# The end of a recommendation network's kernel: two MLP steps moved behind the last tile, the last chunk's activations split over two engines

## The chip, the core and the metric

The kernel runs on one core of a Trainium2 chip. TensorE (PE) multiplies matrices, VectorE (DVE) and ScalarE (ACT) work elementwise and read the PSUM banks that PE writes, GpSimd (POOL) adds in SBUF and starts indirect gathers, and SyncE (SP) starts most of the other DMAs. The metric is the device time of one execution in microseconds. Before the change the median of three runs is 669.56 us (668.85, 669.56 and 675.18).

## The reference, cut to what matters

512 rows (`b`) each gather 39 embeddings (`f`) of 16 numbers (`d`). Three cross layers follow, then a three-step MLP with 400, 512 and 256 inputs:

```python
x0 = xk = e                                   # [512, 39, 16]
for W in (f0, f1, f2):                        # [39*39 or 128*39, 128]
    z = einsum('bfd,bgd->bfgd', x0, xk).reshape(b, f*g, d)
    cur = einsum('bpd,pm->bmd', z, W)         # [512, 128, 16]
    outs.append(cur); xk = cur
z = sum(concatenate(outs, axis=1), axis=-1)   # [512, 384]
h = concatenate([z, dense_ctx], axis=1)       # [512, 400]
h = maximum(h @ W_top1 + b_top1, 0)           # [512, 512]
h = maximum(h @ W_top2 + b_top2, 0)           # [512, 256]
y = h @ W_top3                                # [512, 1]
```

## The kernel before

The order of every engine's work is written out by hand, with semaphores between the engines; nothing is scheduled automatically. The 512 rows are cut into 4 chunks of 128 (`c`, 0 to 3), 16 groups of 32 and 64 tiles of 8 rows (`T`, 0 to 63; `tt = T % 16` counts within a chunk). One tile is 8 rows x 16 positions = 128 partitions.

A tile runs through four engines. PE (`tile`, L491) multiplies it with the layer-2 weights: ten pieces `q` of up to 512 columns, three products each (L511 to L513, high and low parts of the numbers), into a ring of five PSUM banks `ybank`. ACT scales six of the ten pieces (L701) into `prod`, DVE scales and adds the other four (L907) and adds ACT's (L913). POOL folds the sum of a tile to `x2` (L364 to L371), except for the last tile, where DVE does it (`fold_last`, L920 to L929). PE then forms the tile's product `gram` of `x2` with the embeddings (`gram_product`, L487), and ACT copies it out of the bank `gbank` (`gram_out`, L686).

Layer 3 of a chunk needs the `gram` of its 16 tiles. It is 39 products (`layer3`, L559) into the bank `aux`; ACT copies the result as `s3` (L740) and the sum of layer 2 as `sum2` (L737). MLP 1 adds four terms into one bank, 4 x 128 columns wide: `sum1` (L566), `dense` (L572), `sum2` (L578) and `s3` (L579). ACT applies bias and Relu in four pieces (L746, `h1`). MLP 2 is 8 products (L586) and two activations (L753, `h2`). MLP 3 is two products (L593) and a copy into `y` (L759). A matrix product in plain fp32 shows as two records in the trace.

All of this for chunk `c-1` stands in the tiles of chunk `c`, one piece per tile, just ahead of that tile's last layer-2 piece (`slot`, L517): layer 3 in `tt` 1 to 8, MLP 1 in 9 to 11, MLP 2 in `tt` 12 (`MLP2_IN`), MLP 3 in `tt` 13 (`MLP3_IN`). So MLP 2 and 3 of chunk 2 stand in tiles 60 and 61. They share the bank `aux`; the semaphores `aux_full` and `aux_drained` count its uses, four a chunk (`l3_use` to `mlp3_use`).

Chunk 3 has no tiles behind it. Its layer 3 and MLP run in `finish` (L608 on PE, L772 on ACT), one after another: MLP 1's `sum1` and `dense` into `l1bank`, one product that only keeps PE at work (`keep_busy`, L599), the last `gram`, layer 3, the rest of MLP 1, MLP 2, MLP 3, and the DMA of `y`.

## Time and profile before

| what | number |
|---|---|
| median of three runs | 669.56 us |
| the profiled execution, its own time | 673.81 us |
| its span from first to last instruction | 672.0 us |
| PE busy | 648.4 us (96%) |
| DVE busy | 523.7 us (78%) |
| ACT busy | 490.3 us (73%) |
| POOL busy | 434.3 us (65%) |

The profile is of one execution. Its time is 1.81 us longer than its span, which leaves out what lies ahead of the first and behind the last instruction, and 4.25 us longer than the median. A busy PE is an average over stages: in the last 20 us the engines take turns.

### The profile page before, as it was taken

To read this page: it belongs to the slowest core of one execution; us is meant where nothing else is said; L and a number is where in the kernel's file an instruction comes from. 1 tells how busy PE (TensorE), PEld (TensorE's weight loads), DVE (VectorE), ACT (ScalarE), POOL (GpSimd) and SP (SyncE) were. 2 spreads that over 40 slices of the span, in tenths; PEclk is the share of its full clock that TensorE was granted. 3 is DMA by queue.
4 is the path that set the end of the run, shared out by engine and by line. 5 is a ranking of instruction groups with operands and counts; after the bars stand their busy time and mean duration, and the time that the engine had idled before them with its cause. 6 is when DMAs were issued, how large, how long until landed. Compare 5 with 4: busy or idle time off the path is not lost.

```text
span 672.0 us, 10949 instructions
## 1 busy us (share of the span) xinstructions
PE 648.4 (96%) x2900; PEld 497.3 (74%) x2900; DVE 523.7 (78%) x1327; ACT 490.3 (73%) x1677; POOL 434.3 (65%) x420
## 2 busy tenths in 40 slices
PE   4995999999999999999999999999999999999997
PEld 1673677777777778778777877777777787777876
DVE  3696789897886888887897888878796887887770
ACT  1582778787886777777887768778787777878871
POOL 7775796978876676765778676667768662442210
PEclk9896999999999999999999999999999999999999
DMA  4643229241414050230404123040411303000000
GB/s 116 151 131 100 73 62 284 63 119 21 124 14 132 3 139 5 46 99 13 133 2 121 24 58 88 13 133 3 112 34 34 111 14 129 1 6 1 2 0 1
DMA packets 64908, 45.64 MB, mean 68 GB/s; under 512 B 36437, under 2 KB 47647, under 8 KB 64846
## 3 DMA queue, kind: packets, MB, share of 16 engines
q1 hardware_dynamic: 54335, 40.25, 21.6%
q0 software_dynamic: 5120, 1.32, 2.0%
q10 hardware_dynamic: 5391, 3.37, 1.8%
q8 instruction: 23, 0.38, 0.2%
q14 instruction: 39, 0.32, 0.1%
HBM read 38.47 MB, written 5.22 MB: 65 GB/s over the span
## 4 chain that ended last, share of the span: by engine, by line
PE 93%; DVE 3%; ACT 2%; DMA 1%; issue 1%; ACTq 0%; DVEq 0%
PE ybank L511 21%; PE ybank L513 21%; PE ybank L512 21%; PE l1bank L470 13%; PE gbank L487 6%; PE aux L559 5%; PE gbank L599 1%; ACT prod L701 1%; PE aux L586 1%; DVE pairs L861 1%; PE gbank L416 1%; PE l1bank L441 1%; DVE scaled L907 1%; DMA prod<-in_w1b 1%; DVE added L913 0%
## 5 line engine op out<-in xcount | busy, mean ns | idle before, releaser
L701 ACT ACTIVATE prod<-ybank,x0pos 128x128 f32<-128x128 f32 x1536 | 416.6, 384 | 67.9 <-PE ybank L513 41.4
L511 PE MATMUL ybank<-w2h,x1h 128*128 128x512 f32 (+1 forms) x640 | 262.9, 411 | 1.8 <-DVE x1l L840 1.1
L907 DVE SCALAR_TENSOR_TENSOR scaled<-ybank,x0pos,scaled 128x128 f32<-128x128 f32 x704 | 199.1, 343 | 81.5 <-PE ybank L513 80.9
L513 PE MATMUL ybank<-w2h,x1l 128*128 128x512 f32 (+1 forms) x640 | 247.2, 386 | 0.0
L512 PE MATMUL ybank<-w2l,x1h 128*128 128x512 f32 (+1 forms) x640 | 246.8, 386 | 0.0
L345 POOL DMA_INDIRECT rows<-in_table,row_ids x150 | 171.6, 1144 | 38.8 <-issue 33.4
L364 POOL TENSOR_TENSOR both<-scaled,added 128x512 f32<-128x512 f32 x63 | 82.2, 1304 | 159.2 <-DVE added L913 158.9
L913 DVE TENSOR_TENSOR added<-prod,added 128x512 f32<-128x512 f32 x192 | 142.8, 744 | 7.1 <-ACT prod L701 5.8
L511 PEld LDWEIGHTS ybank<-w2h,x1h 128*128 128x128 f32 x640 | 120.6, 189 | 31.8 <-DVE scaled L907 4.0
L512 PEld LDWEIGHTS ybank<-w2l,x1h 128*128 128x128 f32 x640 | 120.6, 188 | 25.6 <-issue 0.2
L513 PEld LDWEIGHTS ybank<-w2h,x1l 128*128 128x128 f32 x640 | 120.4, 188 | 23.3
L470 PE MATMUL l1bank<-pairs,w 117*128 117x512 f32 (+1 forms) x210 | 100.6, 597 | 6.9 <-DVE pairs L861 6.9
L356 POOL TENSOR_TENSOR pairs<-pairs,factor 117x512 f32<-117x512 f32 (+1 forms) x60 | 87.8, 1476 | 0.0
L907 DVE SCALAR_TENSOR_TENSOR scaled<-ybank,x0pos,prod 128x128 f32<-128x128 f32 x256 | 71.9, 343 | 20.1 <-ACT prod L701 12.3
L686 ACT COPY gram<-gbank 128x320 f32<-128x320 f32 x64 | 47.4, 740 | 26.5 <-PE gbank L487 26.5
L470 PEld LDWEIGHTS l1bank<-pairs,w 117*128 117x128 f32 (+1 forms) x210 | 39.7, 190 | 35.6 <-issue 25.9
L913 DVE TENSOR_TENSOR added<-prod 128x512 f32<-128x512 f32 x64 | 64.9, 1014 | 0.3 <-issue 0.3
L366 POOL TENSOR_TENSOR both<-both 128x256 f32<-128x256 f32 x63 | 47.5, 753 | 4.9
L559 PEld LDWEIGHTS aux<-gram,w 128*128 128x128 f32 x312 | 38.7, 192 | 12.8 <-issue 11.5
L487 PE MATMUL gbank<-x0diag,x 128*128 128x320 f32 x128 | 47.7, 454 | 0.5 <-DVE x L929 0.5
L559 PE MATMUL aux<-gram,w 128*128 128x128 f32 x312 | 39.0, 275 | 0.8 <-ACT gram L686 0.8
L371 POOL TENSOR_TENSOR x<-both 128x128 f32<-128x128 f32 x63 | 34.7, 551 | 4.9
(76 smaller groups left out, 244.6 us busy)
## 6 DMA issues: line engine op xcount, KB each, us to landing
pairs<-x0t SPq DMA_DIRECT2D x90, 234.0 KB
x0t<-x0per SPq DMA_DIRECT2D x45, 78.0 KB
factor<-x0t SPq DMA_DIRECT2D x45, 78.0 KB
gram<-in_f ACTq DMA_DIRECT2D x3, 832.0 KB, 7.2
rows<-in_table,row_ids POOLq DMA_INDIRECT x150
pairs<-x0t SPq DMA_DIRECT2D x15, 156.0 KB
x0diag<-x0pos SPq DMA_DIRECT2D x120, 10.0 KB
bounce<-rows SPq DMA_DIRECT2D x15, 80.0 KB, 1.6
```

What stands on the lines that cost most here:

```text
L345: nc.gpsimd.indirect_dma_start(rows[:, p, k, :], None, t["table"], bass.IndirectOffsetOnAxis(ap=row_ids[:, at:at + 1].bitcast(u32), axis=0 ...
L356: nc.gpsimd.tensor_tensor(pairs[0:n, p, k, :], pairs[0:n, p, k, :], factor[0:n, p, :], ALU.mult).then_inc(ppairs_ready, 1)
L364: nc.gpsimd.tensor_tensor(both[:], scaled[:, slot, :], added[:, slot, :], ALU.add).then_inc(joined, 1)
L470: last = nc.tensor.matmul(l1bank[:], w1[0:n, k, :], pairs[0:n, p, k, :], start=(k == 0), stop=(k == NK - 1))
L487: nc.tensor.matmul(gbank[:, 0:TB * FP], x2[:, i, :], x0diag[:, group % 2, i, :, :].rearrange("p r f -> p (r f)"), start=True, stop=True).t ...
L511: nc.tensor.matmul(out, x1h[:, p, pos], high, start=True, stop=False)
L512: nc.tensor.matmul(out, x1h[:, p, pos], low, start=False, stop=False)
L513: nc.tensor.matmul(out, x1l[:, p, pos], high, start=False, stop=True).then_inc(y_ready, 1)
L559: last = nc.tensor.matmul(out, w3[:, f, :], right, start=(f == 0), stop=(f == F0 - 1))
L701: done = nc.scalar.activation(prod[:, n % PRODS, j * M:(j + 1) * M], ybank[q % RING][:, j * M:(j + 1) * M], ACT.Copy, scale=x0pos[:, p, i, ...
L907: last = nc.vector.scalar_tensor_tensor(out=scaled[:, slot, cols], in0=ybank[q % RING][:, cols], scalar=x0pos[:, p, i, f:f + 1], in1=start ...
L913: last = nc.vector.tensor_tensor(added[:, slot, :], terms[0], terms[1] if len(terms) > 1 else added[:, slot, :], ALU.add)
```

## The change

MLP 2 and 3 of chunk 2 leave tiles 60 and 61 and stand in `finish`: MLP 2 between MLP 1's `sum1` and `dense` of chunk 3, where DVE folds the last tile, and MLP 3 behind the last `gram` product. `keep_busy(1)` goes. MLP 1 of chunk 3 is cut in halves in two banks (`l1bank` and `ybank0`), its `sum2` products stand ahead of its `s3` products, and ACT activates the first half of `h1` while DVE activates the second. MLP 2 of chunk 3 also goes into two banks (`ybank1`, `ybank2`), in the order of its inputs, and each engine activates one. New semaphores carry the waits; `l3_use` of the last chunk is one lower, since two of chunk 2's uses of `aux` are now in another place and one of them in another bank.

```diff
--- before.py
+++ after.py
@@ -99,8 +99,9 @@
 
 def l3_use(c):
-    return c * 4
+    return c * 4 - (c == NCH - 1)
 
 
 def mlp1_use(c):
@@ -108,11 +109,11 @@
 
 
 def mlp2_use(c):
-    return c * 4 + 2 - (c == NCH - 1)
+    return c * 4 + 2
 
 
 def mlp3_use(c):
-    return c * 4 + 3 - (c == NCH - 1)
+    return c * 4 + 3
 
 
 def build(nc, t):
@@ -203,10 +204,16 @@
         x2_ready, x0p_full = sem("x2_ready"), sem("x0p_full")
         gram_ready, gram_drained = sem("gram_ready"), sem("gram_drained")
         aux_full, aux_drained = sem("aux_full"), sem("aux_drained")
-        mlp1_full, mlp1_drained = sem("mlp1_full"), sem("mlp1_drained")
+        sum2_ready = sem("sum2_ready")
+        end_mlp1_full, end_h1_ready = sem("end_mlp1_full"), [sem("end_h1_ready0"), sem("end_h1_ready1")]
+        end_mlp2_full, end_h2_ready = sem("end_mlp2_full"), [sem("end_h2_ready0"), sem("end_h2_ready1")]
+        end_mlp3_full, end_y_ready = sem("end_mlp3_full"), sem("end_y_ready")
         out_done = sem("out_done")
         CONSTS = 6
         w2_cut = [F0 * n // W2_PIECES for n in range(W2_PIECES + 1)]
+
+
+        end_mlp1, end_mlp2, end_mlp3 = (l1bank, ybank[0]), (ybank[1], ybank[2]), (ybank[3], gbank)
 
         block = ctx.enter_context(nc.Block())
@@ -321,7 +328,7 @@
                 diagonal(group)
                 if group + 2 < NGROUPS:
                     spread(group + 2)
-            sp.wait_ge(aux_drained, mlp3_use(NCH - 1) + 1)
+            sp.wait_ge(end_y_ready, 2)
             sp.dma_start(t["out"].rearrange("b o -> o b"), y[:]).then_inc(out_done, 16)
             sp.wait_ge(out_done, 16)
@@ -533,9 +540,9 @@
                         mlp1_dense(c - 1, aux)
                     if tt == MLP1_REST_IN:
                         mlp1_rest(c - 1, aux).then_inc(aux_full, 1)
-                    if tt == MLP2_IN:
+                    if tt == MLP2_IN and c < NCH - 1:
                         mlp2(c - 1)
-                    if tt == MLP3_IN:
+                    if tt == MLP3_IN and c < NCH - 1:
                         mlp3(c - 1)
                 if T in X0P_IN:
                     pe.wait_ge(gram_drained, T - 1)
@@ -605,19 +612,60 @@
             keep_busy(6)
             unit0()
 
+            def end_mlp1_half(c, h, k, left, right, start, stop):
+
+                for i in range(2):
+                    cols = slice((2 * h + i) * 128, (2 * h + i + 1) * 128)
+                    last = nc.tensor.matmul(end_mlp1[h][:, i * CH:(i + 1) * CH], left[:, cols] if k is None else left[:, k, cols],
+                                            right, start=start and i == 0, stop=stop and i == 1)
+                return last
+
+            def end_sums(c):
+                for h in range(2):
+                    end_mlp1_half(c, h, 0, wt1, sum1[:, c, :], True, False)
+
+            def end_dense(c):
+                for h in range(2):
+                    end_mlp1_half(c, h, None, wt1d, denseT[:, c * CH:(c + 1) * CH], False, False)
+
+            def end_rest(c):
+                pe.wait_ge(sum2_ready, c + 1)
+                for h in range(2):
+                    end_mlp1_half(c, h, 1, wt1, sum2[:], False, False)
+                pe.wait_ge(aux_drained, l3_use(c) + 1)
+                for h in range(2):
+                    end_mlp1_half(c, h, 2, wt1, s3[:], False, True).then_inc(end_mlp1_full, 1)
+
+            def end_mlp3_of(bank):
+                for k in range(2):
+                    last = nc.tensor.matmul(bank[0:1, 0:CH], wt3[:, k:k + 1], h2[:, k, :], start=(k == 0), stop=(k == 1))
+                last.then_inc(end_mlp3_full, 1)
+
             def finish(c):
+
                 pe.wait_ge(l1_drained, after_group(NGROUPS - 1))
-                mlp1_sum1(c, l1bank)
-                mlp1_dense(c, l1bank)
+                pe.wait_ge(prod_ready, NCH * TPC * NA + ACT_Q.index(RING) + 1)
+                end_sums(c)
+                mlp2(c - 1)
+                end_dense(c)
                 pe.wait_ge(gram_drained, NCH * TPC - 1)
-                keep_busy(1)
                 gram_product(NCH * TPC - 1)
+
+                pe.wait_ge(aux_drained, mlp2_use(c - 1) + 1)
+                end_mlp3_of(end_mlp3[0])
                 layer3(c, range(F0))
-                pe.wait_ge(aux_drained, l3_use(c) + 1)
-                mlp1_rest(c, l1bank).then_inc(mlp1_full, 1)
-                pe.wait_ge(mlp1_drained, 1)
-                mlp2(c)
-                mlp3(c)
+                end_rest(c)
+                for k in range(4):
+                    if k % 2 == 0:
+                        pe.wait_ge(end_h1_ready[k // 2], 1)
+                    for i in range(2):
+                        last = nc.tensor.matmul(end_mlp2[i][:, 0:CH], wt2[:, k, i * 128:(i + 1) * 128],
+                                                h1[:, k, :], start=(k == 0), stop=(k == 3))
+                        if k == 3:
+                            last.then_inc(end_mlp2_full, 1)
+                pe.wait_ge(end_h2_ready[0], 1)
+                pe.wait_ge(end_h2_ready[1], 1)
+                end_mlp3_of(end_mlp3[1])
 
             for T in range(NCH * TPC):
                 if T == TPC:
@@ -717,10 +765,10 @@
                     if tt == L3_LAST:
                         layer3(c - 1)
                     if tt == MLP1_REST_IN:
-                        mlp1(c - 1, aux, aux_full, mlp1_use(c - 1) + 1, aux_drained)
-                    if tt == MLP2_IN:
+                        mlp1(c - 1)
+                    if tt == MLP2_IN and c < NCH - 1:
                         mlp2(c - 1)
-                    if tt == MLP3_IN:
+                    if tt == MLP3_IN and c < NCH - 1:
                         mlp3(c - 1)
                 if T > 0:
                     act.wait_ge(gram_ready, T)
@@ -734,18 +782,19 @@
                 act.wait_ge(gram_drained, (c + 1) * TPC)
                 for at in range(0, CH, half):
                     first = (c * CH + at) % GR
-                    nc.scalar.copy(sum2[:, at:at + half], gram[:, F0, first:first + half])
+                    last = nc.scalar.copy(sum2[:, at:at + half], gram[:, F0, first:first + half])
+                last.then_inc(sum2_ready, 1)
                 act.wait_ge(aux_full, l3_use(c) + 1)
                 for at in range(0, CH, half):
                     last = nc.scalar.copy(s3[:, at:at + half], aux[:, CH - half - at:CH - at])
                 last.then_inc(aux_drained, 1)
 
-            def mlp1(c, bank, full, count, drained):
-                act.wait_ge(full, count)
+            def mlp1(c):
+                act.wait_ge(aux_full, mlp1_use(c) + 1)
                 for i in range(4):
-                    last = nc.scalar.activation(h1[:, i, :], bank[:, i * CH:(i + 1) * CH], ACT.Relu,
+                    last = nc.scalar.activation(h1[:, i, :], aux[:, i * CH:(i + 1) * CH], ACT.Relu,
                                                 bias=bt1[:, i:i + 1])
-                last.then_inc(drained, 1)
+                last.then_inc(aux_drained, 1)
 
             def mlp2(c):
                 act.wait_ge(aux_full, mlp2_use(c) + 1)
@@ -769,13 +818,25 @@
             unit_layer1(0)
             w2_high(2)
 
+            def end_y(c, n):
+                act.wait_ge(end_mlp3_full, n + 1)
+                nc.scalar.copy(y[:, c * CH:(c + 1) * CH], end_mlp3[n][0:1, 0:CH]).then_inc(end_y_ready, 1)
+
             def finish(c):
+                mlp2(c - 1)
                 act.wait_ge(gram_ready, NCH * TPC)
                 gram_out(NCH * TPC - 1)
+                end_y(c - 1, 0)
                 layer3(c)
-                mlp1(c, l1bank, mlp1_full, 1, mlp1_drained)
-                mlp2(c)
-                mlp3(c)
+
+                act.wait_ge(end_mlp1_full, 1)
+                for i in range(2):
+                    last = nc.scalar.activation(h1[:, i, :], end_mlp1[0][:, i * CH:(i + 1) * CH], ACT.Relu,
+                                                bias=bt1[:, i:i + 1])
+                last.then_inc(end_h1_ready[0], 1)
+                act.wait_ge(end_mlp2_full, 1)
+                nc.scalar.activation(h2[:, 0, :], end_mlp2[0][:, 0:CH], ACT.Relu, bias=bt2[:, 0:1]).then_inc(end_h2_ready[0], 1)
+                end_y(c, 1)
 
             for T in range(NCH * TPC):
                 if T == TPC:
@@ -914,6 +975,17 @@
                             added[:, slot, :], terms[0], terms[1] if len(terms) > 1 else added[:, slot, :], ALU.add)
                     last.then_inc(acc_step, 1)
 
+            def finish():
+
+                dve.wait_ge(end_mlp1_full, 2)
+                for i in range(2):
+                    last = nc.vector.tensor_scalar(h1[:, 2 + i, :], end_mlp1[1][:, i * CH:(i + 1) * CH],
+                                                   bt1[:, 2 + i:3 + i], 0.0, ALU.add, ALU.max)
+                last.then_inc(end_h1_ready[1], 1)
+                dve.wait_ge(end_mlp2_full, 2)
+                nc.vector.tensor_scalar(h2[:, 1, :], end_mlp2[1][:, 0:CH], bt2[:, 1:2], 0.0, ALU.add, ALU.max
+                                        ).then_inc(end_h2_ready[1], 1)
+
             def fold_last():
                 slot, tiles = (TPC - 1) % 2, NCH * TPC
                 dve.wait_ge(acc_step, (tiles + 1) * NSTEPS)
@@ -942,6 +1014,7 @@
                 if T in LAST_L1 and T % GT < GT - 1:
                     layer1(LAST_L1[T])
             fold_last()
+            finish()
 
 
 def pair_rows():
```

PE's order in tile 61 before: the last layer-2 pieces of that tile around the slot (`h2` is the output of MLP 2, `x2` that of the fold).

```order
L513 MATMUL ybank3<-w2h,x1l 128x512
L593 MATMUL aux<-h2,wt3 1x128 [waits aux_drained]
L593 MATMUL aux<-h2,wt3 1x128
L487 MATMUL gbank<-x0diag,x2 128x320 [waits gram_drained,x2_ready,diag_in1]
L511 MATMUL ybank4<-w2h,x1h 128x384 [waits acc_step]
```

The same place now (L518 to L520 are the old L511 to L513, L494 the old L487).

```order
L520 MATMUL ybank3<-w2h,x1l 128x512
L494 MATMUL gbank<-x0diag,x2 128x320 [waits gram_drained,x2_ready,diag_in1]
L518 MATMUL ybank4<-w2h,x1h 128x384 [waits acc_step]
L519 MATMUL ybank4<-w2l,x1h 128x384
L520 MATMUL ybank4<-w2h,x1l 128x384
```

The two products of MLP 3 are gone from the slot, and the eight of MLP 2 in the same way from tile 60. PE's order between the last tile and layer 3 of chunk 3, before:

```order
L566 MATMUL l1bank<-sum1,wt1 128x128 [waits l1_drained]
L566 MATMUL l1bank<-sum1,wt1 128x128 x3
L572 MATMUL l1bank<-denseT,wt1d 128x128 x4
L599 MATMUL gbank<-w1 128x512 [waits gram_drained]
L487 MATMUL gbank<-x0diag,x2 128x320 [waits gram_drained,x2_ready]
L559 MATMUL aux<-gram,w3 128x128 [waits aux_drained,gram_drained]
```

The same stretch now (L593 is MLP 2 of chunk 2, L641 its MLP 3, L566 layer 3):

```order
L619 MATMUL ybank0<-sum1,wt1 128x128 x2
L593 MATMUL aux<-h1,wt2 128x128 [waits aux_drained]
L593 MATMUL aux<-h1,wt2 128x128 x7
L619 MATMUL l1bank<-denseT,wt1d 128x128 x2
L619 MATMUL ybank0<-denseT,wt1d 128x128 x2
L494 MATMUL gbank<-x0diag,x2 128x320 [waits gram_drained,x2_ready]
L641 MATMUL ybank3<-h2,wt3 1x128 [waits aux_drained]
L641 MATMUL ybank3<-h2,wt3 1x128
L566 MATMUL aux<-gram,w3 128x128 [waits aux_drained,gram_drained]
```

MLP 2 has come in ahead of `dense`, the filler product is out, and MLP 3 stands between the last `gram` product and layer 3. PE's order behind layer 3, before:

```order
L578 MATMUL l1bank<-sum2,wt1 128x128 [waits aux_drained]
L579 MATMUL l1bank<-s3,wt1 128x128
...
L586 MATMUL aux<-h1,wt2 128x128 [waits aux_drained,mlp1_drained]
L586 MATMUL aux<-h1,wt2 128x128 x7
L593 MATMUL aux<-h2,wt3 1x128 [waits aux_drained]
L593 MATMUL aux<-h2,wt3 1x128
```

And now (L619 is MLP 1, L662 MLP 2, L641 MLP 3, all of chunk 3):

```order
L619 MATMUL l1bank<-sum2,wt1 128x128 [waits sum2_ready]
...
L619 MATMUL ybank0<-sum2,wt1 128x128 x2
L619 MATMUL l1bank<-s3,wt1 128x128 [waits aux_drained]
...
L619 MATMUL ybank0<-s3,wt1 128x128 x2
L662 MATMUL ybank1<-h1,wt2 128x128 [waits end_h1_ready0]
...
L662 MATMUL ybank1<-h1,wt2 128x128 [waits end_h1_ready1]
...
L641 MATMUL gbank<-h2,wt3 1x128 [waits end_h2_ready1,end_h2_ready0]
```

The wait for `s3` has moved behind the four `sum2` products, and MLP 2 waits twice, for one half of `h1` each, where it waited once for all of it.

## Rows read from the trace of the kernel before

**Rows 1.** The profile page: span, and granted clock of PE in 40 slices (tenths).

```profile
span 672.0 us, 10949 instructions
PEclk9896999999999999999999999999999999999999
```

**Rows 2.** Windows by stage (start:end length, busy us (instructions) by engine, PE clock, DMA).

```profile
616.43:625.45 9.02, 9.02 (x50) 7.76 (x49) 6.73 (x20) 8.22 (x29) 2.50 (x3) 1.00 0.00 0
625.45:633.29 7.84, 7.84 (x38) 6.04 (x36) 5.46 (x17) 6.90 (x25) 2.50 (x3) 1.00 0.01 2
633.29:640.62 7.33, 7.33 (x33) 6.08 (x33) 6.02 (x18) 6.54 (x25) 2.49 (x3) 1.00 0.01 3
640.62:647.85 7.23, 7.23 (x33) 5.97 (x32) 6.56 (x20) 6.99 (x26) 2.50 (x3) 1.00 0.00 0
652.61:663.20 10.59, 9.78 (x80) 9.08 (x80) 0.00 (x0) 0.99 (x2) 0.00 (x0) 1.00 0.01 2
663.20:672.00 8.80, 4.70 (x36) 3.97 (x36) 0.00 (x0) 2.29 (x8) 0.00 (x0) 1.00 0.00 0
```

**Rows 3.** Timeline of PE and ACT in tiles 60 and 61: start, us, instruction.

```profile
623.66 1.95 PE L586 MATMUL aux<-h,wt 128*128 128x128 f32 x16
625.45 0.70 PE L487 MATMUL gbank<-x0diag,x 128*128 128x320 f32 x2
632.77 0.60 PE L593 MATMUL aux<-h,wt 128*1 128x128 f32 x4
633.29 0.81 PE L487 MATMUL gbank<-x0diag,x 128*128 128x320 f32 x2
```

**Rows 4.** Timeline from the last tile's end to layer 3 (PE, DVE, ACT).

```profile
648.91 1.05 PE L566 MATMUL l1bank<-sum,wt 128*128 128x128 f32 x8
649.90 1.15 PE L572 MATMUL l1bank<-denseT,wt1d 16*128 16x128 f32 x8
650.98 1.12 PE L599 MATMUL gbank<-w 117*128 117x512 f32 x2
652.26 0.29 DVE L929 TENSOR_TENSOR x<-scaled 128x128 f32<-128x128 f32 x1
652.61 0.81 PE L487 MATMUL gbank<-x0diag,x 128*128 128x320 f32 x2 [0.51 <-DVE x L929]
653.45 0.69 ACT L686 COPY gram<-gbank 128x320 f32<-128x320 f32 x1 [3.50 <-PE gbank L487]
654.20 8.97 PE L559 MATMUL aux<-gram,w 128*128 128x128 f32 x78 [0.78 <-ACT gram L686]
```

**Rows 5.** Timeline from layer 3 to the end (ACT and PE).

```profile
663.21 0.27 ACT L740 COPY s<-aux 128x128 f32<-128x128 f32 x1 [8.73 <-PE aux L559]
663.53 0.49 PE L578 MATMUL l1bank<-sum,wt 128*128 128x128 f32 x2 [0.35 <-ACT s L740]
...
665.19 0.39 PE L579 MATMUL l1bank<-s,wt 128*128 128x128 f32 x2
665.62 1.15 ACT L746 ACTIVATE h<-l1bank,bt 128x128 f32<-128x128 f32 x4 [2.14 <-PE l1bank L579]
666.81 2.05 PE L586 MATMUL aux<-h,wt 128*128 128x128 f32 x16 [1.23 <-ACT h L746]
668.90 0.63 ACT L753 ACTIVATE h<-aux,bt 128x128 f32<-128x128 f32 x2 [2.14 <-PE aux L586]
669.58 0.60 PE L593 MATMUL aux<-h,wt 128*1 128x128 f32 x4 [0.72 <-ACT h L753]
670.22 0.26 ACT L759 COPY y<-aux 1x128 f32<-1x128 f32 x1 [0.69 <-PE aux L593]
```

**Rows 6.** DVE's groups of one shape, 640 to 672 us: busy us, mean ns.

```profile
L907 DVE SCALAR_TENSOR_TENSOR scaled<-ybank,x0pos,scaled 128x128 f32<-128x128 f32 x18 | 5.1, 342 | 0.4 <-PE ybank L513 0.4
```

**Rows 7.** Windows near the start, columns as in Rows 2.

```profile
54.00:58.00 4.00, 1.10 (x2) 0.30 (x2) 4.00 (x2) 0.00 (x0) 3.98 (x4) 0.69 0.10 25
58.00:62.00 4.00, 2.12 (x3) 0.62 (x4) 2.42 (x2) 0.00 (x0) 1.26 (x2) 0.50 0.44 78
```

## The prediction

> **What bounds the kernel now.** I read the page first, then the windows by stage, then the timeline of the last 50 us. The page puts the end of the span at 672.0 us and shows the granted clock of PE low only early in the run [rows 1]. The windows are cut from one `gram` product to the next, so that each holds one tile's work. In all four tile windows PE is busy for the whole window: 9.02 of 9.02, 7.84 of 7.84, 7.33 of 7.33 and 7.23 of 7.23 us, while ACT and DVE have time left [rows 2]. So a tile is bound by PE, and what is taken from PE there shortens the run. The last two windows are different: between 663.20 and the end PE works 4.70 of 8.80 us and ACT 2.29, in turn [rows 2, 5]. That stage is a chain in which each engine waits for the one ahead; there the sum of the links counts, not the work of any one engine.
>
> **The tiles.** Tile 60's window is 9.02 us and tile 61's 7.84; the two windows behind them, without MLP work, are 7.33 and 7.23, mean 7.28 [rows 2]. If tiles 60 and 61 become such windows, they give back 9.02 + 7.84 - 2 x 7.28 = 2.30 us. The rows inside agree: from the first product of MLP 2 to the `gram` product is 625.45 - 623.66 = 1.79 us, from the first of MLP 3 it is 633.29 - 632.77 = 0.52, together 2.31 [rows 3]. I take **-2.3**. The lower bound is nothing, if another engine is then the limit: ACT works 6.99 of the 7.23 us of a window without MLP work [rows 2], so the most that ACT leaves of such a window is 0.24 us, but it is still less than PE's time. ACT also loses the activations of those two steps.
>
> **Ahead of layer 3.** Before, PE starts `sum1` at 648.91 and spends 0.99 us there, 1.08 on `dense` (649.90 to 650.98) and 1.12 on the filler, and then waits 0.51 us for the last `x2`, which DVE finishes at 652.26 + 0.29 = 652.55 [rows 4]. The stretch is thus set by DVE's fold, which the edit leaves alone. Now PE does `sum1`, MLP 2 of chunk 2 and `dense`: 0.99 + 1.79 + 1.08 = 3.86 us, and is free at 652.77 on the old clock, 0.16 behind the old start of the last `gram` product at 652.61. Against that, a `gram` product that follows without a pause takes 0.70 us [rows 3], one behind the wait 0.81 [rows 4]. The net is +0.05; its bounds are 0 and 0.16. I take **+0.1**. MLP 2 costs nothing beside that because DVE's fold covers it; without that cover it would cost 1.79.
>
> The waits that are added here: MLP 2 waits on `aux_drained` for chunk 2's `h1`, written in tile 59, long before. ACT has MLP 2's activations ahead of its last `gram_out`: PE ends MLP 2 about 649.90 + 1.95 = 651.85, ACT's two take 0.63 [rows 5], so ACT is free at 652.5, and its `gram_out` began at 653.45 [rows 4]: 0.9 us to spare. MLP 3 stands between the last `gram` product and layer 3 on PE. Its two products take 0.52 and start about 653.3; layer 3 waits until about 654.2 for ACT's `gram_out`. So MLP 3 lies inside what was a wait of 0.78 us [rows 4], with about 0.4 left. ACT's copy of that `y` comes between `gram_out` and `sum2`; ACT then has 8.7 us until layer 3 ends [rows 5]. Both are costed at nothing; if that cover were gone, MLP 3 would cost 0.52.
>
> **Behind layer 3.** The old chain: layer 3 ends at 654.20 + 8.97 = 663.17, ACT copies `s3` until 663.48, PE starts the eight products of MLP 1's rest at 663.53 and ends them at 665.58, ACT's four activations run from 665.62 to 666.77, MLP 2 from 666.81 to 668.86, two activations from 668.90 to 669.53, MLP 3 from 669.58 to 670.18, and `y` is copied at 670.48 [rows 4, 5].
>
> The new chain on the same clock. A product in a row takes 1.79 / 8 = 0.224 us to the next [rows 3], and the last one ends 0.39 after its start [rows 5]. Layer 3's last product starts at 663.17 - 0.39 = 662.78. The four `sum2` products follow at 663.00, without waiting for `s3`, and last to 663.90; `s3` is ready by 663.53 and the first two of its products start at 663.90 and 664.12. The first bank is full at 664.12 + 0.39 = 664.51, the second at 664.96. ACT starts at 664.55 instead of 665.62: **-1.07**. It has two activations, 0.63 [rows 5], instead of four, 1.15: **-0.52**, and MLP 2 starts at about 665.22. DVE's form (bias and Relu in one instruction, PSUM to SBUF) is not in the trace. Its nearest row is the L907 group, of the same 128x128 shape and also out of PSUM: 0.342 us each [rows 6]; the lower bound is L929's 0.29 [rows 4], the upper twice L907. Two take 0.69 and end at 665.00 + 0.69 = 665.69; PE needs the second half after four products, at 665.22 + 0.90 = 666.12, so DVE's half is hidden with 0.4 to spare. MLP 2 keeps its 2.05 and ends at 667.27. DVE's one activation of `h2` then takes 0.34 where ACT took 0.63 for two, and ACT's own starts one product earlier: **-0.29**. MLP 3, `y` and the output DMA stay as they are. Sum: -1.07 - 0.52 - 0.29 = **-1.9**. With DVE's form twice as slow it would be 1.37 for two, 0.25 us late for MLP 2, and 0.34 late for MLP 3: -1.3. With 0.29 it is -1.95.
>
> **The sum.** -2.3 + 0.1 - 1.9 = -4.1 us. On the profiled execution that is 673.81 - 4.1 = 669.7, a span of 667.9. That execution is 4.25 us above the median of the runs. Its early windows, where PE stands and the clock drops [rows 7], can be such a difference between executions; the edit leaves that stage alone. So I take the same -4.1 off the median: 669.56 - 4.1 = **665.5 us**, -0.6%. A measurement of this kernel can tell about 1% (6.7 us) from no change.
>
> **The rivals.** *The tiles give nothing* (8 in 100): ACT is as near to its limit as 6.99 of 7.23 us, and PE would wait in the bank ring for ACT instead. Against it speaks that PE waits for nobody in those windows. Then only -1.9 + 0.1 remain: 667.8 us.
>
> *The end gives less* (6 in 100): DVE's new form or the second bank costs more than L907. By the bound above, -3.5 in all: 666.1 us; it decides as soon as DVE's two need more than 1.1 us together.
>
> *The clock falls in layer 3, slower than before* (4 in 100). The edit takes the filler product out, and PE has pauses in the last stage. The trace has such a fall: in 54 to 58 us PE worked 1.10 of 4.00 us, and the clock was 0.69 there and 0.50, the 1.2 GHz level, in the next window [rows 7]. Against it: in the last 8.80 us PE worked just over half and the clock stayed at 1.00, which is 2.4 GHz [rows 2], and the edit closes pauses (0.51, and most of 0.78) rather than opening any. If the clock were halved from the last `gram` product on, layer 3 would take 39 x 0.224 = 8.7 us more and the 18 products behind it 18 x 0.224 = 4.0 more: 665.5 + 12.7 = 678.2 us, +1.3%. It decides if PE stands before layer 3 for as long as it did at 54 us; layer 3 alone at half clock gives 674.2.
>
> The Trainium skill (TensorE: Matmul & The Clock Gate, What's actually happening) says that the default state is throttled and that activity releases it, which is a rule against removing a filler product. The trace agrees with it at 54 us, and by this rule the fuller stretch ahead of layer 3 is safer, not riskier.
>
> **How the numbers follow.** The forecast has the remaining 82 in 100. Its own range from the bounds is -4.4 (tiles by the rows, no delay of `gram`, DVE at 0.29) to -3.3 (0.16 delay, slow DVE, windows of 7.33): 665.2 to 666.3 us. The first two rivals reach up to 667.8. What is wider is the execution itself: the four known times go from 668.85 to 675.18. Taken off its own time, the profiled execution would come to 669.7, and the fastest run less 4.4 to 664.4. With 0.7 on either side, the distance between the two fastest known times, the range is 663.7 to 670.4 us; the clock rival stays outside. Chances: faster by over 1% (below 662.9) 0.06, because no term reaches -6.7 and only the spread of executions could; slower by over 1% 0.04, by the clock rival and the same spread; within 1% 0.90.
>
> **What would show it right or wrong.** Right: windows of 7.2 to 7.4 us for tiles 60 and 61, PE busy in all of them; the last `gram` product with no or under 0.1 us of wait, and starting 3.8 to 4.0 us behind the first `sum1` product; layer 3 starting about 5.4 us behind it; 665.62 - 663.17 = 2.45 us from layer 3's end to the first activation of `h1` shrinking to 1.4, and 670.48 - 663.17 = 7.3 us from layer 3's end to `y` shrinking to 5.4. Wrong: a wait of PE for `prod` in tiles 60 to 63; a MLP 2 that waits for DVE's half; a granted clock below 1.00 behind 600 us.

## The result and the profile after

The changed kernel takes 669.78 us, median of 22 runs (663.41 to 671.93), the kernel before, in 22 runs of the same comparison, 673.69 us (668.57 to 675.18). The ratio is 0.9942, 95% interval 0.9919 to 0.9964: faster by 0.6%. The median of three runs from which the prediction set out, 669.56, lies 4.13 us below the one of 22.

The profile after is of an execution of 665.47 us. Page: span and granted clock.

```profile
span 663.7 us, 10946 instructions
PEclk9897999999999999999999999999999999999999
```

The windows answer to [rows 2]: from one `gram` product to the next for tiles 60 to 63 (tile 60 is 612.23 to 619.47), then from the last `gram` product to the end of layer 3, and from there to the end. Columns are those of [rows 2].

```profile
612.23:619.47 7.24, 7.24 (x35) 5.99 (x34) 4.94 (x15) 6.74 (x24) 2.49 (x3) 1.00 0.00 0
619.47:626.69 7.22, 7.22 (x33) 5.97 (x32) 6.55 (x20) 6.98 (x26) 2.50 (x3) 1.00 0.01 2
626.69:633.92 7.23, 7.23 (x34) 5.97 (x32) 6.56 (x20) 6.99 (x26) 2.49 (x3) 1.00 0.01 3
633.92:641.14 7.22, 7.22 (x33) 5.97 (x32) 6.55 (x20) 6.98 (x26) 2.49 (x3) 1.00 0.00 0
646.06:656.60 10.54, 10.28 (x87) 9.50 (x87) 0.00 (x0) 1.03 (x3) 0.00 (x0) 1.00 0.01 2
656.60:663.70 7.10, 4.46 (x37) 3.76 (x35) 0.96 (x3) 1.51 (x5) 0.00 (x0) 1.00 0.00 0
```

The four windows are now alike and PE is busy in all of them: together they last 28.91 us, against 9.02 + 7.84 + 7.33 + 7.23 = 31.42 before [rows 2]. The last window is 7.10 us where it was 8.80. The timeline answers to [rows 4, 5]: PE from the last tile's end, with the ACT and DVE rows that stand between.

```profile
642.21 0.61 PE L619 MATMUL l1bank<-sum,wt 128*128 128x128 f32 x4
643.10 1.95 PE L593 MATMUL aux<-h,wt 128*128 128x128 f32 x16
645.56 0.29 DVE L1001 TENSOR_TENSOR x<-scaled 128x128 f32<-128x128 f32 x1
646.06 0.81 PE L494 MATMUL gbank<-x0diag,x 128*128 128x320 f32 x2
646.80 0.60 PE L641 MATMUL ybank<-h,wt 128*1 128x128 f32 x4
647.65 8.97 PE L566 MATMUL aux<-gram,w 128*128 128x128 f32 x78 [0.26 <-ACT gram L734]
656.46 0.61 PE L619 MATMUL l1bank<-sum,wt 128*128 128x128 f32 x4
658.00 0.63 ACT L834 ACTIVATE h<-l1bank,bt 128x128 f32<-128x128 f32 x2 [1.07 <-PE l1bank L619]
658.45 0.61 DVE L982 TENSOR_SCALAR h<-ybank,bt 128x128 f32<-128x128 f32 x2 [12.60 <-PE ybank L619]
658.68 2.05 PE L662 MATMUL ybank<-h,wt 128*128 128x128 f32 x16 [0.27 <-ACT h L834]
660.55 0.37 ACT L838 ACTIVATE h<-ybank,bt 128x128 f32<-128x128 f32 x1 [1.92 <-PE ybank L662]
660.77 0.35 DVE L986 TENSOR_SCALAR h<-ybank,bt 128x128 f32<-128x128 f32 x1 [1.71 <-PE ybank L662]
661.27 0.60 PE L641 MATMUL gbank<-h,wt 128*1 128x128 f32 x4 [0.54 <-DVE h L986]
661.90 0.26 ACT L823 COPY y<-gbank 1x128 f32<-1x128 f32 x1 [0.99 <-PE gbank L641]
```

The last `gram` product no longer waits, since PE is what comes late now; its wait of 0.51 us in [rows 4] is gone. Layer 3's wait went from 0.78 to 0.26 us. Behind layer 3 the chain to `y` is 662.16 - 656.62 = 5.54 us where it was 7.31 [rows 4, 5].

Counted from the same point of the program, the `gram` product that opens tile 60's window, the end of the span is 672.0 - 616.43 = 55.57 us away before [rows 1, 2] and 663.7 - 612.23 = 51.47 after. The stretch that the change touches is 4.10 us shorter, to the tenth what was forecast; in part this is luck, since the terms missed by some tenths in both directions (below). The rest of the difference of the two spans, 8.3 - 4.1 = 4.2 us, was there when the window opened (616.43 against 612.23), in a part of the run that the change leaves alone. Where it comes from is in the windows that answer to [rows 7]:

```profile
54.00:58.00 4.00, 3.80 (x9) 1.71 (x10) 1.25 (x3) 0.00 (x0) 3.98 (x3) 0.63 0.03 2
58.00:62.00 4.00, 4.00 (x11) 3.15 (x11) 1.48 (x4) 1.51 (x5) 3.37 (x4) 0.52 0.28 40
```

PE works 7.80 of these 8 us, where it worked 3.22 [rows 7]; the clock is low in both. Both kernels' runs fall into two groups and the experiments below show that this stretch is why: 8 of the 22 runs of before lie between 668.57 and 669.97 and 14 between 673.26 and 675.18; after, 8 between 663.41 and 666.79 and 14 between 668.23 and 671.93. The change lowers both groups: their medians go from 669.40 to 664.87 and from 673.95 to 670.30 us, 4.5 and 3.7 us. Two of the three runs first known were of the lower one, the profiled execution (673.81) of the upper.

### The profile page after: what moved, and what is told of

Read it like the earlier page. It is cut to its first block, busy times and chain, and to the rows that moved or that the text cites. A ratio compares the mean times of both kernels' runs of the same rounds, so it can differ in the third digit from the quotient of the medians.

```text
span 663.7 us, 10946 instructions
## 1 busy us (share of the span) xinstructions
PE 646.7 (97%) x2898; PEld 497.3 (75%) x2898; DVE 520.6 (78%) x1330; ACT 489.3 (74%) x1674; POOL 438.6 (66%) x420
## 4 chain that ended last, share of the span: by engine, by line
PE 95%; DVE 2%; DMA 1%; ACT 1%; issue 1%; ACTq 0%; DVEq 0%
PE ybank L518 21%; PE ybank L520 21%; PE ybank L519 21%; PE l1bank L477 14%; PE gbank L494 6%; PE aux L566 5%; PE gbank L606 1%; PE gbank L423 1%; PE aux L593 1%; DMA prod<-in_w1b 1%; PE l1bank L448 1%; DVE scaled L968 1%; PE aux L579 0%; PE ybank L442 0%; ACT prod L749 0%
## 5 line engine op out<-in xcount | busy, mean ns | idle before, releaser
L518 PE MATMUL ybank<-w2h,x1h 128*128 128x512 f32 (+1 forms) x640 | 263.2, 411 | 1.8 <-DVE x1l L901 0.9
L520 PE MATMUL ybank<-w2h,x1l 128*128 128x512 f32 (+1 forms) x640 | 247.3, 386 | 0.0
L352 POOL DMA_INDIRECT rows<-in_table,row_ids x150 | 176.0, 1173 | 38.8 <-issue 33.2
L518 PEld LDWEIGHTS ybank<-w2h,x1h 128*128 128x128 f32 x640 | 120.7, 189 | 31.9 <-DVE scaled L968 4.0
L520 PEld LDWEIGHTS ybank<-w2h,x1l 128*128 128x128 f32 x640 | 120.5, 188 | 23.4
L566 PEld LDWEIGHTS aux<-gram,w 128*128 128x128 f32 x312 | 38.7, 192 | 12.1 <-issue 11.5
L494 PE MATMUL gbank<-x0diag,x 128*128 128x320 f32 x128 | 47.6, 453 | 0.0
L566 PE MATMUL aux<-gram,w 128*128 128x128 f32 x312 | 39.0, 275 | 0.3 <-ACT gram L734 0.3
```

What stands on the lines that cost most here:

```text
L352: nc.gpsimd.indirect_dma_start(rows[:, p, k, :], None, t["table"], bass.IndirectOffsetOnAxis(ap=row_ids[:, at:at + 1].bitcast(u32), axis=0 ...
L494: nc.tensor.matmul(gbank[:, 0:TB * FP], x2[:, i, :], x0diag[:, group % 2, i, :, :].rearrange("p r f -> p (r f)"), start=True, stop=True).t ...
L518: nc.tensor.matmul(out, x1h[:, p, pos], high, start=True, stop=False)
L520: nc.tensor.matmul(out, x1l[:, p, pos], high, start=False, stop=True).then_inc(y_ready, 1)
L566: last = nc.tensor.matmul(out, w3[:, f, :], right, start=(f == 0), stop=(f == F0 - 1))
```

## Experiments

Two questions were open, each with two answers. On the change: the tiles and the end each give what the sum says, or one of them gives nothing. On the spread: theory C, that VectorE and GpSimd collide early in the run, or rival D, that the start's transfers land sooner or later.

The profile of before shows what C rests on. For each group of rows from group 1 on, the inputs of layer 1, the products of two embeddings (`pairs`), are multiplied in seven pieces, three on VectorE (L861) and four on GpSimd (L356), with both inputs in SBUF. Those of group 1, and PE's product that needs VectorE's second piece, from the timeline:

```profile
53.43 0.68 DVE L861 TENSOR_TENSOR pairs<-pairs,factor 117x512 f32<-117x512 f32 x1
54.03 5.79 DVE L861 TENSOR_TENSOR pairs<-pairs,factor 117x512 f32<-117x512 f32 x1
54.35 4.92 POOL L356 TENSOR_TENSOR pairs<-pairs,factor 117x512 f32<-117x512 f32 x4
59.88 2.08 PE L470 MATMUL l1bank<-pairs,w 117*128 117x512 f32 x2 [4.52 <-DVE pairs L861]
```

And after, where GpSimd is still in a gather and comes when VectorE is done:

```profile
53.28 2.79 POOL L352 DMA_INDIRECT rows<-in_table,row_ids  x1 [0.30 <-issue]
53.37 1.89 DVE L922 TENSOR_TENSOR pairs<-pairs,factor 117x512 f32<-117x512 f32 x3
56.09 4.95 POOL L363 TENSOR_TENSOR pairs<-pairs,factor 117x512 f32<-117x512 f32 x4
```

One multiplication of VectorE takes 0.68 us or 5.79, and PE waits 4.52 us for the slow one.

**GpSimd behind VectorE, with and without the change** (`before_ordered`, `after_ordered`). One wait, in GpSimd's `multiply_pairs`, of either kernel:

```diff
+                if group == 1:
+                    pool.wait_ge(vpairs_ready, NU * NK + 3)
                 pool.wait_ge(factor_in[p], from_unit1(group, 16 * SPT))
```

> The kernel before, with one wait added: GpSimd multiplies its four pieces of group 1's pairs only after VectorE has multiplied its three (two SBUF inputs each). Theory C (collision): the executions of the kernel before fall into two groups (668.6 to 670.0 and 673.3 to 675.2 us) because VectorE's second multiplication is held until GpSimd's four are done when they start side by side (6.99 us for three in the profile of before, 1.89 in that of after). By C the upper group goes and all runs lie at 668.5 to 670.5. Rival D: the spread comes from how fast the start's DMAs land; then both groups stay, and the median stays near 673.7.

> The changed kernel with the same wait. Theory C: only the lower group of its runs stays, 663.4 to 666.8 us. The theory of the prediction: 4.1 us below the kernel before with the same wait (about 665.4). Rival 'the tiles give nothing': 1.8 us below it. Rival D: two groups, 664 to 667 and 668 to 672, as without the wait.

Measured on one chip, where the kernel before itself had 16 of its 29 runs between 672.1 and 677.2 (median 672.74): before with the wait 668.75 us, 12 runs from 666.30 to 670.50; after with the wait 664.87, 6 runs from 663.76 to 666.54. The upper group is gone from both. The difference of the two, 3.9 us, is the change's (forecast 4.1). The profile of `before_ordered` shows the wait at work:

```profile
51.79 0.97 POOL L345 DMA_INDIRECT rows<-in_table,row_ids  x1 [0.30 <-issue]
51.87 1.89 DVE L863 TENSOR_TENSOR pairs<-pairs,factor 117x512 f32<-117x512 f32 x3
53.84 4.96 POOL L358 TENSOR_TENSOR pairs<-pairs,factor 117x512 f32<-117x512 f32 x4 [1.07 <-DVE pairs L863]
```

GpSimd's gather is as short here (0.97 us) as in the profile of before (0.98), so it would have met VectorE; it waits 1.07 us instead, and VectorE's three take 1.89 us. So it is the wait that keeps the two apart. Rival D falls as the reason for the two groups: the transfers are the same.

Inside the lower group up to 4 us of spread remain (666.30 to 670.50). A likely part is a second meeting that the wait leaves: in the profiles of three versions with it (`tiles_only`, `after_s3first`, `after_act_only`) VectorE's next addition starts beside the last two of GpSimd's four multiplications and takes 2.98 or 2.99 us in place of 0.68, and from 62 to 100 us PE is busy for 35.84 to 36.63 of 38 us, against 37.63 to 37.66 in all other profiles. From `tiles_only`:

```profile
59.27 2.99 DVE L925 TENSOR_TENSOR added<-prod,added 128x512 f32<-128x512 f32 x1
```

**Each half of the change alone**, both with that wait. `tiles_only` moves MLP 2 and 3 of chunk 2 behind the last tile and keeps the old end; `end_only` is the opposite. The core of the first, on PE (left out: MLP 3 of chunk 2 into `ybank[3]`):

```diff
-                    if tt == MLP2_IN:
+                    if tt == MLP2_IN and c < NCH - 1:
...
                 mlp1_sum1(c, l1bank)
+                mlp2(c - 1)
                 mlp1_dense(c, l1bank)
                 pe.wait_ge(gram_drained, NCH * TPC - 1)
-                keep_busy(1)
                 gram_product(NCH * TPC - 1)
+                pe.wait_ge(aux_drained, mlp2_use(c - 1) + 1)
...
                 layer3(c, range(F0))
                 pe.wait_ge(aux_drained, l3_use(c) + 1)
                 mlp1_rest(c, l1bank).then_inc(mlp1_full, 1)
```

> Only the first half of the change, with the same wait: MLP 2 and 3 of the third chunk leave tiles 60 and 61 for the end (MLP 2 ahead of dense, MLP 3 behind the last gram product, filler product out); the last chunk's MLP stays as before, one bank, ACT alone. The prediction: -2.3 +0.1 = -2.2 us against the kernel before with the wait, and PE windows of 7.2 us in tiles 60 and 61. Rival 'the tiles give nothing': 0.

> Only the second half, with the same wait: MLP 2 and 3 of the third chunk stay in tiles 60 and 61 and the filler product stays; the last chunk's MLP 1 in two banks, sum2 ahead of s3, activations on ACT and DVE. The prediction: -1.9 us against the kernel before with the wait (the profile of after reads -1.8). Rival 'the end gives less': -1.3. If the halves add, the whole change is -2.2 -1.8 = -4.0.

Measured in the same comparison: 667.02 us (12 runs) and 667.42 (12), so -1.73 and -1.33 against 668.75, together 3.06 of the 3.88 us. By the medians alone the second half would even be at its rival's -1.3. But medians over such spreads are known to some tenths at best, so the trace has to size the halves. From the `gram` product that opens tile 60's window to layer 3, and from layer 3's end to the end of the copy of `y`:

| kernel | to layer 3, us | layer 3's end to `y`, us |
|---|---|---|
| before | 654.20 - 616.43 = 37.77 | 670.48 - 663.17 = 7.31 |
| before_ordered | 646.71 - 608.95 = 37.76 | 662.98 - 655.68 = 7.30 |
| tiles_only | 647.15 - 611.73 = 35.42 | 663.41 - 656.13 = 7.28 |
| end_only | 648.72 - 610.94 = 37.78 | 663.23 - 657.69 = 5.54 |
| after | 647.65 - 612.23 = 35.42 | 662.16 - 656.62 = 5.54 |

In the traces the halves add exactly: -2.35 from the tiles and the stretch ahead of layer 3, -1.77 from the end. "The tiles give nothing" and "the end gives less" both fall. The rows of `tiles_only` show two of the windows, from one `gram` product to the next:

```profile
611.73 0.70 PE L491 MATMUL gbank<-x0diag,x 128*128 128x320 f32 x2
618.96 0.70 PE L491 MATMUL gbank<-x0diag,x 128*128 128x320 f32 x2
626.19 0.70 PE L491 MATMUL gbank<-x0diag,x 128*128 128x320 f32 x2
```

and those of `end_only` the chain behind layer 3:

```profile
648.72 8.97 PE L569 MATMUL aux<-gram,w 128*128 128x128 f32 x78 [0.78 <-ACT gram L734]
662.97 0.26 ACT L823 COPY y<-gbank 1x128 f32<-1x128 f32 x1 [0.99 <-PE gbank L644]
```

**The end, step by step**: three versions, all with the wait on GpSimd, each sized in the profile of one execution. In the eight profiles with the new end as it is, layer 3's end to `y` takes 5.53 or 5.54 us, so a difference of 0.05 can be read. `after_s3first` puts PE's wait for `s3` back ahead of the `sum2` products:

```diff
                 pe.wait_ge(sum2_ready, c + 1)
+                pe.wait_ge(aux_drained, l3_use(c) + 1)
                 for h in range(2):
                     end_mlp1_half(c, h, 1, wt1, sum2[:], False, False)
-                pe.wait_ge(aux_drained, l3_use(c) + 1)
```

> The changed kernel in order (GpSimd after VectorE in group 1), with the wait for s3 put back ahead of the sum2 products of the last chunk's MLP 1. The prediction: the four sum2 products no longer hide ACT's copy of s3, PE waits 0.35 us again between layer 3 and MLP 1, and everything behind it is 0.5 us later (0.9 us of products start at the s3 copy's end, 663.53 on the old clock, in place of 663.00). So from layer 3's end to y 6.0 us against 5.5. Rival: nothing, if PE's queue had started sum2 late anyway.

```profile
648.26 8.97 PE L568 MATMUL aux<-gram,w 128*128 128x128 f32 x78 [0.26 <-ACT gram L736]
657.68 0.68 PE L621 MATMUL l1bank<-sum,wt 128*128 128x128 f32 x4 [0.45 <-ACT s L791]
663.19 0.25 ACT L825 COPY y<-gbank 1x128 f32<-1x128 f32 x1 [0.99 <-PE gbank L643]
```

From layer 3's end (657.23) to `y` (663.44) is 6.21 us instead of 5.54: letting the `sum2` products start ahead of the wait for `s3` is worth 0.67 us, 0.17 more than expected. PE's wait came to 0.45 us where 0.35 was expected.

`after_act_only` gives all six activations of the last chunk to ACT, in the same two banks with the same waits of PE; VectorE's part is removed (cut: the second piece of `h2` in the same way):

```diff
                 last.then_inc(end_h1_ready[0], 1)
+                act.wait_ge(end_mlp1_full, 2)
+                for i in range(2):
+                    last = nc.scalar.activation(h1[:, 2 + i, :], end_mlp1[1][:, i * CH:(i + 1) * CH], ACT.Relu,
+                                                bias=bt1[:, 2 + i:3 + i])
+                last.then_inc(end_h1_ready[1], 1)
```

> The changed kernel in order, with all six activations of the last chunk on ACT, in the same two banks. The prediction: h1's second half is ready at 664.55 + 1.15 = 665.7 on the old clock, before PE needs it (666.1), so it costs nothing; only h2 gets longer, 0.3 us. So VectorE's share of the gain is 0.3 us, the halves and their separate waits the rest. Rival 'it is VectorE': 0.5 us for h1 and 0.3 for h2, 0.8 us in all.

```profile
657.95 0.63 ACT L841 ACTIVATE h<-ybank,bt 128x128 f32<-128x128 f32 x2
658.11 2.05 PE L664 MATMUL ybank<-h,wt 128*128 128x128 f32 x16 [0.27 <-ACT h L836]
659.98 0.37 ACT L845 ACTIVATE h<-ybank,bt 128x128 f32<-128x128 f32 x1 [1.40 <-PE ybank L664]
660.24 0.36 ACT L847 ACTIVATE h<-ybank,bt 128x128 f32<-128x128 f32 x1
660.75 0.60 PE L643 MATMUL gbank<-h,wt 128*1 128x128 f32 x4 [0.58 <-ACT h L847]
661.38 0.26 ACT L825 COPY y<-gbank 1x128 f32<-1x128 f32 x1 [0.78 <-PE gbank L643]
```

Layer 3's end (647.08 + 8.97 = 656.05) to `y` (661.64) is 5.59 us, 0.05 more than with VectorE. So VectorE brings 0.05 us, not 0.3 and not 0.8. Of `h2`, ACT's first piece runs from 659.98, beside MLP 2's last product, because its bank is full one product earlier; the second follows 0.26 later. So what shortens `h1` and `h2` is nearly all the second bank and the separate waits, not the second engine; which of the two does how much was not tried.

`after_filler` puts the filler product back:

```diff
                 pe.wait_ge(gram_drained, NCH * TPC - 1)
+                keep_busy(1)
                 gram_product(NCH * TPC - 1)
```

> The changed kernel in order, with the filler product put back ahead of the last gram product. PE is already 0.15 us late there, so the filler is no longer covered by VectorE's fold: +0.95 to +1.1 us between the first sum1 product and layer 3 (5.4 to 6.4 us), and no change of the granted clock, which is 1.00 there either way. Rival 'the clock needs it': layer 3 shorter than the 8.97 us it takes without it.

```profile
639.78 0.49 PE L621 MATMUL l1bank<-sum,wt 128*128 128x128 f32 x3
643.63 1.13 PE L608 MATMUL gbank<-w 117*128 117x512 f32 x2
644.60 0.70 PE L496 MATMUL gbank<-x0diag,x 128*128 128x320 f32 x2
646.08 8.97 PE L568 MATMUL aux<-gram,w 128*128 128x128 f32 x78 [0.26 <-ACT gram L737]
640.00:655.00 15.00, 14.74 (x119) 13.24 (x118) 3.32 (x8) 2.45 (x7) 0.00 (x0) 1.00 0.01 1
```

From the first `sum1` product to layer 3 it takes 6.30 us, against 647.65 - 642.21 = 5.44 without it: the filler costs 0.86 us, a little less than the 0.95 to 1.1 expected. It delays the last `gram` product by 0.97 us, and that product takes 0.70 us behind it in place of 0.81. Layer 3 is 8.97 us and the clock 1.00 either way, so nothing was lost by taking it out.

**The collision, forced.** A first try, `after_collide`, let GpSimd start after VectorE's first multiplication instead of its third (`NU * NK + 1`).

> The changed kernel with GpSimd's wait set to the first of VectorE's three multiplications of group 1 in place of the third, so that GpSimd's four start while VectorE has two left. Theory C: VectorE is held until GpSimd is done, about 7 us for its three as in the profile of before, in nearly every execution; median 669 to 672 us, 4 to 6 above the version that waits for all three (664.9). Rival: the wait itself changes the start in another way (gathers of GpSimd later or earlier), then this one is as fast as the other.

It came out at 664.95 us (median of 7 runs), not at the expected 669 to 672, and says nothing on C: in its profile GpSimd's gather before the multiplications took 2.79 us and ended 0.8 us behind VectorE's third multiplication, so the two did not meet. On that chip all ten runs of before, too, lay in the lower group, between 667.14 and 669.64. `after_forced` also makes VectorE's second wait for GpSimd's first:

```diff
+                    if group == 1 and k == ks[1]:
+                        dve.wait_ge(ppairs_ready, 1)
                     n = PAIR_ROWS[k]
                     dve.wait_ge(shifted_in[p][k], from_unit1(group, 16))
```

> The changed kernel with the two engines made to overlap in group 1: GpSimd starts its four multiplications when VectorE has done its first, and VectorE starts its second when GpSimd has done its first (1.3 us later). (The earlier try did not overlap them: GpSimd was still in a gather of 2.79 us when VectorE finished.) Theory C, VectorE is held until GpSimd is done: its second multiplication lasts about 3.7 us in place of 0.68 (5.79 in the profile of before), PE's first wait for it is about as long as there, and the run is 4 to 5 us longer than the ordered one on the same chip. Rival S, the engines only slow each other: VectorE's two last about 1.5 us each (as the additions at 592.59 and 594.14 us in the profile of before), and the run is 2 to 3 us longer. Rival D: no change beyond the 1.3 us of the wait.

> The changed kernel as it is, on the chip of the two others, so that the three share their runs of before. Theory C: its runs lie with the ordered ones where GpSimd's gather holds on past VectorE's three, and with the forced ones where it does not; against before 4.1 us less where both are in the same group.

> The changed kernel with GpSimd behind VectorE in group 1, again, on the chip of the two others. Theory C: one group of runs, 663.5 to 667, whatever before does on this chip; 4 to 5 us below the forced overlap.

```profile
55.05 4.92 POOL L365 TENSOR_TENSOR pairs<-pairs,factor 117x512 f32<-117x512 f32 x4
56.36 4.16 DVE L926 TENSOR_TENSOR pairs<-pairs,factor 117x512 f32<-117x512 f32 x1 [2.15 <-POOL pairs L365]
60.58 2.08 PE L479 MATMUL l1bank<-pairs,w 117*128 117x512 f32 x2 [4.96 <-DVE pairs L926]
58.00:62.00 4.00, 1.42 (x2) 0.50 (x2) 3.13 (x2) 0.00 (x0) 1.97 (x2) 0.50 0.32 51
```

Measured on one chip: forced 670.07 us (10 runs, 669.34 to 672.51), the changed kernel as it is 669.92 (3 of 10 runs from 663.05 to 666.34, 7 from 669.66 to 670.67), ordered 664.11 (4 runs, 662.97 to 665.68). VectorE's multiplication lasts 4.16 us, until GpSimd's last is done (55.05 + 4.92 = 59.97), and PE waits 4.96 us; in the window from 58 to 62 us PE works 1.42 us and the clock is 0.50, as before [rows 7]. The forced version, its added wait included, makes all runs like the upper group, the ordered one all like the lower, and the plain one has both. Forced is 6.0 us above ordered, more than the 4 to 5 expected: VectorE first waits 2.15 us for GpSimd, and the hold is 4.16 us, not 3.7. Where both kernels are in the upper group (17 of 19 runs of before on this chip), the medians are 674.12 and 670.02, the expected 4.1 us apart. Rival S (the engines only slow each other) falls here with the 4.16, and rival D with the 6.0.

The Trainium skill (SBUF — State Buffer, Summary: rules for kernel authors) says that when a VectorE instruction has two SBUF inputs and a GpSimd instruction reads SBUF, the second one to issue fully blocks until the first finishes. The rows agree that one is held in full. They do not show that it is the second one: in before the trace has the held multiplication start at 54.03 and GpSimd's first at 54.35. And in group 1 the hold went on through the GpSimd instructions that followed, to 0.55 us behind the last one (59.27 to 59.82, 59.97 to 60.52). It does not always: later in the profile of before, one of the rows that rival S rests on,

```profile
592.59 1.52 DVE L913 TENSOR_TENSOR added<-prod 128x512 f32<-128x512 f32 x1
```

ends at 594.11, 0.55 us behind the first of two GpSimd multiplications in a row (592.26 to 593.56), while the second goes on to 595.24. Why VectorE gets no turn in group 1 is open.

Also open is why a given execution of the plain kernel falls on one side. The gather is the sign: 2.79 us where GpSimd came late and 0.98 where it came in time to collide, with VectorE's start 0.08 or 0.09 us behind the gather's in both.

The changed kernel with the wait beats both kernels: 664.87 and 664.11 us, ratios to before 0.9897 (0.985 to 0.9944) and 0.9887 (0.9824 to 0.995), 1.0 and 1.1% below before. On the one chip where both ran, 664.11 (4 runs) stands against 669.92 us (10 runs, most of the upper group) for the changed kernel without it.

## Why the prediction was right or wrong

**What bounds it: right.** PE is busy for the whole of the four windows, and ACT's 6.99 of 7.23 us held nothing up. The chain behind layer 3 is links in turn.

**The tiles, forecast -2.3: right, a little small.** The four windows shrank by 2.51 us together. The step took 7.28 us, the mean of two windows, for a tile without MLP work; behind another such tile it is 7.22 to 7.24.

**Ahead of layer 3, forecast +0.1: right.** PE starts the last `gram` product 3.85 us behind the first `sum1` (3.86 was worked out) and without a wait; layer 3 comes 5.44 us behind it, against 5.29 before: +0.15. The net of +0.05 that was worked out counted on 0.70 us for a `gram` product without a wait; this one took 0.81, so the delay stayed whole. That 0.81 goes with a wait was misread: [rows 3] has it at 633.29 without one. The cover was real, and just full: one more product there costs 0.86 us. MLP 3 fits in layer 3's wait, of which 0.26 is left, not 0.4.

**Behind layer 3, forecast -1.9: right in the sum (-1.77), wrong in one term.** From layer 3's end to the first activation is 658.00 - 656.62 = 1.38 us (1.4 was worked out, 2.45 before), two activations take 0.63, MLP 2 2.05. MLP 3, however, starts 0.15 us behind VectorE's last activation (661.12 to 661.27), where one link was taken at 0.05. It is 0.15 with ACT alone as well (660.60 to 660.75), so the second engine is not the reason; both versions have two separate waits there where before has one, and no run tries one wait alone. So the term for `h2`, -0.29, came to -0.18 (MLP 2's end to MLP 3 takes 0.54 us, 0.72 before), and it was put down to VectorE: with ACT alone it is still -0.13. VectorE's new instruction was sized well from the L907 row, 0.35 us against 0.342 [rows 6].

**The clock: right.** It is 1.00 in all windows behind 600 us, with and without the filler.

The three terms thus missed by -0.2, +0.05 and +0.1 us, and the misses cancel in the sum. The lower bound of -4.4 does not follow from the bounds as stated, which give -2.31 + 0 - 1.95 = -4.3; nothing rests on that tenth.

**The step that failed is the base.** "So I take the same -4.1 off the median": the -4.1 held, the median did not. The 669.56 of three runs fell into the lower of two groups 4.5 us apart; 22 runs have 673.69, and the changed kernel 669.78 where 665.5 was forecast. That the range, up to 670.4, still holds it is due to its upper end, which was taken from the profiled execution, one of the upper group (673.81 - 4.1 = 669.7). The working saw in [rows 7] that the start can differ between executions, but took that for noise around the median, without asking what held PE there, though VectorE was busy 4.00 of 4.00 us with two instructions in that very row. What held PE is the collision, with 4.52 us of PE's wait in the profiled execution.

With it failed a second sentence, for which no working is given: that a measurement of this kernel can tell about 1% from no change. With 22 runs of each kernel the interval of the ratio, 0.9919 to 0.9964, is 0.45% wide and leaves 1 outside, so a gain of 0.6% is told from none. The change is within 1%, as the chance of 0.90 had it, and 4.1 us less was right; what does not hold is that so much can't be told from no change.

## To carry to other kernels

Where one engine binds, work moved to a place where that engine waits anyway gives back its full length, up to the length of the wait: here 2.35 us for ten products, and one more product there costs 0.86. At an end that runs in turn, look first for products that don't need the late input (0.67 us here) and for a second bank so that the next engine can start on a half; a second engine for the halves may bring next to nothing (0.05). And before a gain of 0.6% is read off medians, ask why the runs lie in two groups: the reason can be worth more than the change.

## What the runs showed of the hardware

A VectorE multiplication with two inputs in SBUF, 0.68 us alone, took 5.79 us beside four GpSimd multiplications in a row and 4.16 beside the last three of four, and a VectorE addition took 2.99 beside the last two; each ended only behind the last of them. At 592.59 us in the profile of before an addition ended behind the first of two, after 1.52 us; what decides between the two is not known.

The reverse is seen too, though no run was made to test it: GpSimd's gather ahead of its multiplications took 2.76 to 2.79 us in seven profiles, ending 0.8 us behind three such VectorE multiplications; 1.59 us in the forced version, which has one VectorE multiplication there, again ending 0.8 us behind it; and 0.97 or 0.98 in the five others, with VectorE's start 0.06 to 0.09 us behind the gather's in all of them.

The two groups of runs, 4.5 us apart, are one such meeting that some executions have and others do not.
